# Low parts of the coming group's first norm: from VectorE to GpSimd

## The chip, the cores and the metric

One Trainium2 chip, and of it one core. Its engines work side by side and meet only at semaphores: TensorE (PE, matrix products; its weight loads are listed as PEld), VectorE (DVE), ScalarE (ACT), GpSimd (POOL) and the DMA queue that SyncE (SP) feeds. The metric is the device time of one execution in microseconds. Lower is better.

## The reference, cut to what matters

One decoder layer on 128 sequences of 128 tokens with 256 features, all in fp32:

```python
x = x + attn(layernorm(x))                    # softmax over a banded, sigmoid-weighted score; one head
x = x + xattn(layernorm(x), ctx, ctx)         # mLSTM-like: 8 heads, decay from a cumulative log-sigmoid, head norm
x = x + ffn(layernorm(x))                     # 256 -> 1024 -> 256, gelu, with adapter terms built from tokens
```

In the first of the three the layer-normed input is projected by one folded matrix for queries and keys and by another for the values. Only this first norm is touched here.

## The kernel before, in words

The 128 sequences are worked off in 32 groups of four (`G = 4`, 512 tokens). The stages of a group are spread over several steps of one software pipeline. In step `it` the kernel works on the first norm and projection of group `it + 1` ("coming", steps -1 to 30), on the self-attention of group `it` ("own", 0 to 31), on the cross-attention of group `it - 1` ("cross", 1 to 32) and on the FFN of group `it - 2` ("ffn", 2 to 33). Step -1 is part of the setup. Steps 2 to 30 are one hardware loop; the others are written out. A full step has all four stages.

Within a step the order on each engine is that of the program text, written by hand; nothing reorders it. An engine takes one instruction after another and stops at a wait for a semaphore. Each result has a counter of its own (`xn1h_ok`, `xn1l_ok`, ...), which the producer raises and the consumers wait for.

Precision: TensorE multiplies rounded fp32 (`F32R`). To keep precision an operand is split into a rounded high part and the rest, a low part: `xn1h` is the rounded copy of the transposed norm `xn1T`, and `xn1l` is `xn1T - xn1h`. Both are 128 x 2 x 512, worked in two halves (`KD = 2`). They lie in the same memory as `xn3h` and `xn3l`, so the trace calls them by those names.

The end of a full step, engine by engine:

- TensorE: transposes the coming group's `xn1` (`turn_xn1`, L1223), turns the fourth sequence's heads (`turn_h(3)`, L1513), then `down(2)` (L1460) and its adapter product (L1479), then `project`: products with `xn1h` (L1243, L1250), a wait for `xn1l_ok`, products with `xn1l` (L1255 into four banks, L1260 into two), then `down(3)` and its adapter product (L1479, bank UA). The next step begins with the transposes of `xn3` (L1223 into QQ and DD), which wait for the norm's output `xn_ok[2]`.
- ScalarE: copies `xn1T` out of PSUM (L648), takes the root for the head norm (L830, L831), copies `xn1h` (L666, two halves), then waits for TensorE to finish the projection and copies `V` (L672) and the first half of `qT` (L687), then the logarithm and root for the two norms of the step (`ln_root`, L632 and L633, fed by `ve`), then the second half of `qT`.
- VectorE: sums of the last sequences' heads (L1109, L1112, L1114), the clamp of their denominators (L1165 to L1167), the head norm's root by one Newton step (L1173 to L1176, on `hrs`), the scaling of all heads (`Ng`, L1180), the two low parts (L903, in `xn1_low`), the residual sum `x3` (L1187, in the tile `xg`), the statistics (L858), mean and variance (L865 to L871, `ve`), a wait for the root, the Newton step (L876 to L879), and the application of the norm (L887, four times `x3`, four times `x2`).
- GpSimd: in each step `vc` (L595, L601), `xb` (L605), `xg` (L612), and one product of the heads with their weights for each of the four sequences (L618, `Ng` from `HT`), each behind VectorE's `cd_ok` (L1112).

Of the kernel before, what the change touches and what calls it, by code (L numbers as in the profile page):

```python
# [27 lines left out]
F32 = mybir.dt.float32  # L28
# [3 lines left out]
ALU = mybir.AluOpType  # L32
# [7 lines left out]
KD = D // P  # L40
# [80 lines left out]
def build(nc, x, ctx_in, W_qkv, b_qkv, W_proj, b_proj, Wi_w, Wi_b, Wf_w, Wf_b, gn_w, gn_b,  # L121
# [4 lines left out]
    COMING = Stage(-1, NG - 2)  # L126
# [5 lines left out]
    with ctx:  # L132
        def sb(name, shape, dt=F32):
            return ctx.enter_context(nc.sbuf_tensor(name, shape, dt))
# [6 lines left out]
        def per_step(name, stage, per):  # L141

            c = Counter(sem(name), stage, per, 0 if stage is COMING else 1)
            if stage is not COMING:
                opened.append(c)
            return c

        def run(engine, step, chain=None, end=NG - 1):

            for it in range(FIRST_LOOPED):  # L150
                step(it)
            with engine.Fori(FIRST_LOOPED, end) as it:
                step(it)
                if chain is not None:
                    chain.end(LOOPED)
            for it in range(end, LAST + 1):
                step(it)
# [39 lines left out]
        xn1T = sb("xn1T", [P, KD, N])  # L197
# [49 lines left out]
        xn1h, xn1l = xn3h, xn3l  # L247
# [104 lines left out]
        xn1T_ok = per_step("xn1T_ok", COMING, 2)  # L352
# [12 lines left out]
        xn1h_ok = per_step("xn1h_ok", COMING, KD)  # L365
        xn1l_ok = per_step("xn1l_ok", COMING, KD)
# [158 lines left out]
        def _(pool):  # L525
# [64 lines left out]
            def step(it):  # L590
                if CROSS.on(it):
                    pool.wait_ge(ctx_loaded.h, ctx_loaded.at(it, 0))
                    pool.wait_ge(ve_ok.h, ve_ok.at(it, 1))
                    heads = vc[:, :, :].rearrange("p b (h d) -> p (b h) d", h=HEADS)
                    pool.tensor_tensor(heads[:, :, 0:HD - 1], heads[:, :, 0:HD - 1],  # L595
                                       heads[:, :, HD - 1:HD].broadcast_to([P, G * HEADS, HD - 1]),
                                       ALU.subtract).then_inc(diff_ok.h, 1)
                    pool.wait_ge(diff_ok.h, diff_ok.at(it, 1))
                    last = heads[:, :, HD - 1:HD]
                    ones = one[:, 0:1].unsqueeze(1).broadcast_to([P, G * HEADS, 1])  # L600
                    pool.tensor_tensor(last, ones, ones, ALU.mult).then_inc(vc_ok.h, 1)  # L601

                if SELF.on(it):
                    pool.wait_ge(xb_loaded.h, xb_loaded.at(it, 16))
                    pool.tensor_tensor(xb[:, :, :], xb[:, :, :], cvp[:, :].unsqueeze(1).broadcast_to([P, G, D]),  # L605
                                       ALU.add).then_inc(xb_ok.h, 1)
                if CROSS.on(it):
                    pool.wait_ge(y_ok.h, y_ok.at(it, 1))
                    pool.wait_ge(x2_ok.h, x2_ok.at(it, 0))
                    pool.wait_ge(xn_ok[2].h, xn_ok[2].at(it, 0))  # L610
                    pool.wait_ge(xf_ok.h, xf_ok.at(it, 1))
                    pool.tensor_tensor(xg[:, :, :], x2[:, :, :], gnb_b[:, :].unsqueeze(1).broadcast_to([P, G, D]),  # L612
                                       ALU.add).then_inc(xg_ok.h, 1)
                if CROSS.on(it):
                    for b in range(G):
                        pool.wait_ge(HT_ok.h, HT_ok.at(it, b + 1))
                        pool.wait_ge(cd_ok.h, cd_ok.at(it, b + 1))
                        pool.tensor_tensor(Ng[:, b, :].rearrange("p (k n) -> p k n", k=2), HT[:, b % 2, :, 0:P],  # L618
                                           gnw_b[:, :].rearrange("p (k n) -> p k n", k=2), ALU.mult)\
                            .then_inc(ng_ok.h, 1)  # L620

            run(pool, step)


# [222 lines left out]
        def _(dve):  # L847
# [51 lines left out]
            def xn1_low(it):  # L899
                dve.wait_ge(up_mm.h, up_mm.at(it, KH))  # L900
                for c in range(KD):
                    dve.wait_ge(xn1h_ok.h, xn1h_ok.at(it, c + 1))
                    dve.tensor_tensor(xn1l[:, c, :], xn1T[:, c, :], xn1h[:, c, :].bitcast(F32), ALU.subtract)\  # L903
                       .then_inc(xn1l_ok.h, 1)
# [68 lines left out]
            def step(it):  # L973
                coming, own, cross, ffn = COMING.on(it), SELF.on(it), CROSS.on(it), FFN.on(it)
# [196 lines left out]
                if cross:  # L1171
# [7 lines left out]
                    heads = Ng[:, :, :].rearrange("p b (h d) -> p (b h) d", h=HEADS)  # L1179
                    normed = v.mark(dve.tensor_tensor(heads, heads, hrs[:, :].unsqueeze(2).broadcast_to(  # L1180
                        [P, G * HEADS, HD]), ALU.mult))
                if coming:
                    xn1_low(it)
                if cross:
                    dve.wait_ge(xg_ok.h, xg_ok.at(it, 1))
                    dve.wait_ge(v.h, v.upto(normed))
# [22 lines left out]
                if isinstance(it, int):  # L1209
                    v.end()  # L1210

            run(dve, step, v)


# [416 lines left out]
```

## Time and profile before

| what | value |
|---|---|
| median of 3 executions | 1849.2 us (1847.55 to 1849.93) |
| the profiled execution, device time | 1848.03 us |
| its span in the trace | 1846.3 us |
| TensorE busy | 1772.4 us (96%), 14172 products |
| VectorE busy | 1331.0 us (72%) |
| ScalarE busy | 1151.9 us (62%) |
| GpSimd busy | 317.5 us (17%), 301 instructions |
| busy share of the DMA engines | 18.9% |

Shares are averages over the whole span. The fill (the first 130 us or so) and the last two steps are different from the 29 full steps between them. "Idle before, releaser" in a row is the time in which an engine did nothing ahead of an instruction, and what ended it.

### The profile page before, as it was taken

The numbers are of one execution on the slowest core, as the hardware profiler recorded it, in microseconds if no ns is written. First come the engines' busy times: TensorE is split into PE (matmuls) and PEld (weight loads), VectorE is DVE, ScalarE is ACT, GpSimd is POOL, SyncE is SP. The second block draws the span as 40 slices with busy tenths as digits, with TensorE's granted clock in tenths as the row PEclk, the third lists the DMA queues.
The fourth block names the chain that finished last, engine by engine and source line by source line (L and its number), as shares of the span: only waits on it lengthen the run. The fifth ranks groups of instructions, "written<-read, shape, count | busy, mean of one in ns | idle before, by whom it ended". The sixth has DMA issues, their size and how long they took to land.

```text
span 1846.3 us, 44235 instructions
## 1 busy us (share of the span) xinstructions
PE 1772.4 (96%) x14172; PEld 1377.2 (75%) x14172; DVE 1331.0 (72%) x3869; ACT 1151.9 (62%) x2634; POOL 317.5 (17%) x301
## 2 busy tenths in 40 slices
PE   5669999999999999999999999999999999999897
PEld 4557777877777787777777777777877777777675
DVE  4677777777777777777777777777777777777752
ACT  1456766666676666667666667666666776666552
POOL 2011211111221111122111212211111221112110
PEclk8889999999999999999999999999999999999998
DMA  5111212221121222112122211212221211221100
GB/s 135 35 39 35 60 37 60 60 59 48 35 60 37 60 60 59 47 37 60 37 60 60 59 38 46 59 38 60 60 58 32 53 49 48 60 60 40 23 15 26
DMA packets 222639, 92.35 MB, mean 50 GB/s; under 512 B 150785, under 2 KB 222082, under 8 KB 222610
## 3 DMA queue, kind: packets, MB, share of 16 engines
q1 hardware_dynamic: 222610, 91.99, 18.9%
q8 instruction: 15, 0.25, 0.1%
q14 instruction: 14, 0.11, 0.0%
HBM read 70.71 MB, written 16.78 MB: 47 GB/s over the span
## 4 chain that ended last, share of the span: by engine, by line
PE 93%; DVE 4%; ACT 1%; issue 1%; DMA 0%; SPq 0%; DVEq 0%; ACTq 0%
PE UA L1460 11%; PE TA L1460 6%; PE UB L1398 6%; PE GT L1460 5%; PE TB L1398 5%; PE PV L1398 5%; PE UA L1423 3%; PE GT L1471 3%; PE TA L1360 3%; PE QQ L1223 3%; PE TA L1398 3%; PE UA L1398 3%; PE DD L1223 2%; PE PV L1506 2%; PE QQ L1491 2%; PE UB L1506 2%
## 5 line engine op out<-in xcount | busy, mean ns | idle before, releaser
L1099 DVE TENSOR_TENSOR C<-qT,QKs 128x512 f32<-128x512 f32 x256 | 178.3, 716 | 181.4 <-ACT qT L759 178.6
L1460 PE MATMUL UA<-W2f,hs_all 128*128 128x256 f32 x1024 | 231.5, 379 | 0.0
L1460 PEld LDWEIGHTS UA<-W2f,hs_all 128*128 128x128 f32 x1024 | 194.4, 190 | 30.5 <-issue 0.2
L618 POOL TENSOR_TENSOR Ng<-HT,gnw_b 128x256 f32<-128x256 f32 x128 | 93.2, 728 | 506.8 <-DVE cden L1112 502.3
L595 POOL TENSOR_TENSOR vc<-vc 128x992 f32<-128x992 f32 x32 | 58.9, 1842 | 632.6 <-DVE ve L871 631.9
L612 POOL TENSOR_TENSOR xg<-x,gnb_b 128x1024 f32<-128x1024 f32 x32 | 75.4, 2356 | 298.2 <-DVE nmx L1065 281.7
L1460 PE MATMUL TA<-W2f,hs_all 128*128 128x256 f32 x512 | 120.8, 379 | 0.0
L1460 PE MATMUL GT<-W2f,hs_all 128*128 128x256 f32 x512 | 115.7, 379 | 0.0
L672 ACT ACTIVATE V<-QQ 128x260 f32<-128x260 f32 x32 | 12.4, 388 | 159.5 <-PE QQ L1255 159.5
L1460 PEld LDWEIGHTS GT<-W2f,hs_all 128*128 128x128 f32 x512 | 94.9, 190 | 11.6
L1460 PEld LDWEIGHTS TA<-W2f,hs_all 128*128 128x128 f32 x512 | 94.9, 190 | 11.3
L740 ACT ACTIVATE QKs<-DD 128x512 f32<-128x512 f32 x64 | 38.3, 599 | 95.8 <-PE DD L1423 95.8
L704 ACT ACTIVATE xn3T<-QQ 128x512 f32<-128x512 f32 x32 | 19.1, 597 | 105.8 <-PE QQ L1223 105.8
L1023 DVE COPY acs<-DD 32x256 f32<-32x256 f32 x32 | 13.2, 411 | 99.3 <-PE DD L1356 99.3
L1423 PEld LDWEIGHTS UA<-xn2T,ctxT 32*128 32x128 f32 x512 | 63.3, 190 | 26.5 <-issue 12.7
L605 POOL TENSOR_TENSOR xb<-xb,cvp 128x1024 f32<-128x1024 f32 x32 | 75.9, 2373 | 30.0 <-DMA xb<-x 17.8
L1423 PE MATMUL UA<-xn2T,ctxT 32*128 32x128 f32 x512 | 75.6, 288 | 3.3 <-ACT QKs L740 2.2
L1223 PE MATMUL QQ<-ident,xn 128*128 128x128 f32 x380 | 62.4, 288 | 14.8 <-DVE xn L887 13.4
L1423 PE MATMUL GT<-xn2T,ctxT 32*128 32x128 f32 x512 | 75.7, 288 | 0.0
L1423 PE MATMUL QQ<-xn2T,ctxT 32*128 32x128 f32 x512 | 75.6, 288 | 0.0
L1423 PE MATMUL DD<-xn2T,ctxT 32*128 32x128 f32 x512 | 75.6, 288 | 0.0
L759 ACT ACTIVATE qT<-DD 128x512 f32<-128x512 f32 x128 | 73.8, 577 | 2.5 <-DVE C L1099 1.4
(384 smaller groups left out, 5277.8 us busy)
## 6 DMA issues: line engine op xcount, KB each, us to landing
xin<-x SPq DMA_DIRECT2D x32, 512.0 KB, 4.4
xb<-x SPq DMA_DIRECT2D x32, 512.0 KB, 4.1
blocks<-ctx SPq DMA_DIRECT2D x256, 64.0 KB, 2.0
vc<-ctx SPq DMA_DIRECT2D x32, 512.0 KB, 3.6
out<-ot SPq DMA_DIRECT2D x32, 512.0 KB, 3.2
Ev<-xn SPq DMA_DIRECT2D x512, 1.0 KB
hs_all<-L_ffn_W SPq DMA_DIRECT2D x4, 512.0 KB, 9.0
E<-xn SPq DMA_DIRECT2D x128, 16.0 KB
```

The lines of the kernel that those rows point to most:

```text
L595: pool.tensor_tensor(heads[:, :, 0:HD - 1], heads[:, :, 0:HD - 1], heads[:, :, HD - 1:HD].broadcast_to([P, G * HEADS, HD - 1]), ALU.subtra ...
L605: pool.tensor_tensor(xb[:, :, :], xb[:, :, :], cvp[:, :].unsqueeze(1).broadcast_to([P, G, D]), ALU.add).then_inc(xb_ok.h, 1)
L612: pool.tensor_tensor(xg[:, :, :], x2[:, :, :], gnb_b[:, :].unsqueeze(1).broadcast_to([P, G, D]), ALU.add).then_inc(xg_ok.h, 1)
L618: pool.tensor_tensor(Ng[:, b, :].rearrange("p (k n) -> p k n", k=2), HT[:, b % 2, :, 0:P], gnw_b[:, :].rearrange("p (k n) -> p k n", k=2), ...
L759: act.activation(dx[hf], DB[hf][:, :], ACT.Exp)\
L1099: dve.tensor_tensor(C[:, b % 2, :, half], dx[hf].rearrange("p (h i) -> p h i", h=HEADS), QKs[:, b, :, half], ALU.mult)\
L1223: ins = pe.transpose(banks[c][:, b * S:(b + 1) * S], src[:, b, c * P:(c + 1) * P], ident[:, :])
L1360: ins = pe.matmul(TAB[0][:, b * S:(b + 1) * S], qT[:, k, b * S:(b + 1) * S], xn1T[:, k, b * S:(b + 1) * S], start=(k == 0), stop=(k == 1))
L1398: pe.matmul(UP[i][:, :], w[:, k, hc * P:(hc + 1) * P], xt[:, k, :], start=(w is W1h and xt is xn3h and k == 0), stop=False)
L1423: ins = pe.matmul(QKB[r][:, (2 * b + f) * P:(2 * b + f + 1) * P], ctxT[lane, f, tok], xn2T[lane, f, tok], start=True, stop=True)
L1460: ins = pe.matmul(OB[b][:, 0:D], hs_all[:, k, b * S:(b + 1) * S], W2f[:, k, :], start=(i == 0), stop=(i == KH - 1))
L1506: ins = pe.matmul(bank[q:q + 32, (h // 4) * P:(h // 4 + 1) * P], vc[:, b, HD * h:HD * h + HD], C[:, b % 2, h, :], start=True, stop=True)
```

## The change

The two subtractions `xn1l = xn1T - xn1h` of every step with a coming group leave VectorE's program (where they stood between the scaling of `Ng` and the sum `x3`) and become GpSimd's last work of the step, behind the fourth sequence's head product. On GpSimd they wait for `xn1T_ok` and `xn1h_ok`, half by half, and raise the same counter `xn1l_ok` as before. Shape, operands and buffers stay the same. VectorE's wait for `up_mm` ahead of them goes with them; ScalarE's copy to `xn1h` has that wait already. The setup's call for group 0 (`xn1_low(-1)`) stays on VectorE.

```diff
@@ gpsimd, step(it) @@
                     for b in range(G):
                         ...
                             .then_inc(ng_ok.h, 1)
+                if COMING.on(it):
+                    for c in range(KD):
+                        pool.wait_ge(xn1T_ok.h, xn1T_ok.at(it, c + 1))
+                        pool.wait_ge(xn1h_ok.h, xn1h_ok.at(it, c + 1))
+                        pool.tensor_tensor(xn1l[:, c, :], xn1T[:, c, :], xn1h[:, c, :].bitcast(F32), ALU.subtract)\
+                            .then_inc(xn1l_ok.h, 1)
@@ vector, step(it) @@
                     normed = v.mark(dve.tensor_tensor(heads, heads, hrs[:, :].unsqueeze(2).broadcast_to(
                         [P, G * HEADS, HD]), ALU.mult))
-                if coming:
-                    xn1_low(it)
                 if cross:
                     dve.wait_ge(xg_ok.h, xg_ok.at(it, 1))
```

## Rows read from the trace of the kernel before

**Rows 1.** Busy time by stretch: from:to, length, busy (x instructions) by engine, clock, DMA

```profile
core 0: us, PE busy (x) PEld busy (x) DVE busy (x) ACT busy (x) POOL busy (x), PEclk, DMA share, GB/s
100.00:1000.00 900.00, 890.29 (x7188) 692.68 (x7188) 674.37 (x1979) 589.73 (x1356) 157.81 (x132) 0.99 0.19 51
```

**Rows 2.** Waits of TensorE and VectorE: us in total, times, longest

```profile
PE QQ L1223 <- DVE xn L887: 13.4, 4, 5.5
...
DVE nt L876 <- ACT rs L633: 31.9, 34, 6.6
```

**Rows 3.** Timeline of VectorE at the end of step 18: start, duration, instruction

```profile
1035.70 0.17 DVE L1112 TENSOR_TENSOR cden<-cden,HT 128x8 f32<-128x8 f32 x1
1035.94 0.42 DVE L1114 TENSOR_REDUCE v<-sq 128x8 f32<-128x256 f32 x1
1036.40 0.38 DVE L1165 TENSOR_SCALAR cden<-cden 128x32 f32<-128x32 f32 x1
...
1038.45 0.19 DVE L1176 TENSOR_TENSOR hrs<-hrs 128x32 f32<-128x32 f32 x1
1038.67 1.23 DVE L1180 TENSOR_TENSOR Ng<-Ng,hrs 128x1024 f32<-128x1024 f32 x1
1039.81 1.29 DVE L903 TENSOR_TENSOR xn3l<-xn1T,xn3h 128x512 fp32r<-128x512 f32 x2
1041.02 1.22 DVE L1187 TENSOR_TENSOR xg<-Ng,xg 128x1024 f32<-128x1024 f32 x1
...
1044.43 0.17 DVE L871 TENSOR_TENSOR ve<-ve,half_gap 128x8 f32<-128x8 f32 x1
...
1046.26 1.78 DVE L887 TENSOR_SCALAR xn<-xg,mean,rs 128x256 f32<-128x256 f32 x4
```

**Rows 4.** Timeline of ScalarE at the end of step 18

```profile
1037.65 0.58 ACT L666 ACTIVATE xn3h<-QQ 128x512 fp32r<-128x512 f32 x1
1038.13 0.59 ACT L666 ACTIVATE xn3h<-DD 128x512 fp32r<-128x512 f32 x1
...
1044.30 0.69 ACT L687 ACTIVATE qT<-TA,cq 128x512 f32<-128x512 f32 x1
1044.88 0.20 ACT L632 ACTIVATE lv<-ve 128x8 f32<-128x8 f32 x1
```

**Rows 5.** Timeline of TensorE at the end of step 18

```profile
1042.67 0.40 PE L1255 MATMUL QQ<-Wvh,xn3l 128*128 128x260 f32 x2
...
1048.01 0.59 PE L1479 MATMUL UA<-Ev,gT 128*128 128x256 f32 x2
1048.44 0.60 PE L1223 MATMUL QQ<-ident,xn 128*128 128x128 f32 x4
```

**Rows 6.** Timeline of GpSimd at the end of step 18

```profile
1036.01 0.73 POOL L618 TENSOR_TENSOR Ng<-HT,gnw_b 128x256 f32<-128x256 f32 x1 [0.99 <-DVE cden L1112]
```

**Rows 7.** Two lines over the whole run: ns min/median/max, first and last start

```profile
L618 POOL TENSOR_TENSOR Ng<-HT,gnw_b x128: 722/728/738, 104.8 to 1794.0; 128x256 f32<-128x256 f32 x128
...
L1028 DVE TENSOR_TENSOR em<-acs x32: 278/279/2071, 86.6 to 1767.1; 32x128 f32<-32x128 f32 x32
```

**Rows 8.** Timeline of step 1, GpSimd and VectorE

```profile
86.16 2.34 POOL L605 TENSOR_TENSOR xb<-xb,cvp 128x1024 f32<-128x1024 f32 x1
86.58 2.07 DVE L1028 TENSOR_TENSOR em<-acs 32x128 f32<-32x128 f32 x1
...
125.10 0.17 DVE L876 TENSOR_TENSOR nt<-rs 128x8 f32<-128x8 f32 x1 [2.28 <-ACT rs L633]
```

**Rows 9.** Timeline of the end of step 30, GpSimd, VectorE and TensorE

```profile
1685.90 1.84 POOL L595 TENSOR_TENSOR vc<-vc 128x992 f32<-128x992 f32 x1 [0.36 <-DMA vc<-ctx]
...
1685.19 0.38 DVE L1165 TENSOR_SCALAR cden<-cden 128x32 f32<-128x32 f32 x1
...
1686.58 1.20 DVE L1173 TENSOR_TENSOR hrs<-hrs 128x32 f32<-128x32 f32 x1 [0.22 <-ACT hrs L831]
...
1695.83 1.76 DVE L887 TENSOR_SCALAR xn<-xg,mean,rs 128x256 f32<-128x256 f32 x4
...
1696.81 0.59 PE L1479 MATMUL UA<-Ev,gT 128*128 128x256 f32 x2
1697.85 0.63 PE L1223 MATMUL QQ<-ident,xn 128*128 128x128 f32 x4 [0.44 <-DVE xn L887]
```

## The prediction

> **What bounds the kernel now.** I read the page first, for the busy shares: TensorE's is by far the highest. By the table of stretches it is busy for 890.3 of 900 us from 100 to 1000 us, at a granted clock of 0.99 of the full one, 2.4 GHz [rows 1]. The waits by engine, taken over the whole run, show what is left: TensorE waited for the norm's output (`xn`, L887) four times in all, 13.4 us together [rows 2], and all four lie in the fill and the last steps. The same view cut to 137 to 1680 us, steps 2 to 29, lists no wait of TensorE at all. So in those steps time is lost only if something makes TensorE wait that doesn't today, and nothing is gained by making another engine faster.
>
> Then I read the timeline of one steady step (step 18; its bounds follow from L1165, which comes at 1036.40 there and at 1685.19 in step 30, 54.07 us a step). VectorE ends its step with one chain: four small operations on `hrs`, the head scaling `Ng` (1.23 us), the two low parts (1.29 us as a pair; they start at 1039.81 and the next one at 1041.02, so they cost 1.21 us), the sum `x3`, its statistics, `ve` [rows 3]. ScalarE turns `ve` into `rs`, VectorE applies it (L887), TensorE turns the result over. How tight is this?
> - The low parts: ready at 1041.10. TensorE starts their first product at 1042.67 [rows 3, 5]: 1.57 us to spare.
> - `ve`: ready at 1044.60 (1044.43 + 0.17). ScalarE's queue reaches the logarithm at 1044.88, because `V` and the first half of `qT` are copied ahead of it [rows 3, 4]: about a quarter of a microsecond to spare.
> - `xn`: the four applications of `x3` end at 1048.04, and TensorE turns them over at 1048.44, 0.43 us behind the start of the adapter product, with no idle time shown [rows 3, 5].
>
> **What the change removes.** VectorE loses 1.21 us ahead of `x3`. By itself this is worth nothing in steps 2 to 29: `ve` would come 1.21 us earlier and wait for ScalarE's place in its queue (1044.88), so `rs` and everything behind it stays where it is. That alone would give 1848 us for the profiled execution.
>
> **What it adds.** Two subtractions of 128x512 on GpSimd. No row shows that shape there. Its 128x256 product takes 0.728 us (the median of 128), its 128x1024 sum 2.34 us [rows 7, 8]. Of the way from 256 to 1024 elements, 512 is a third: 0.728 + (2.34 - 0.728)/3 = 1.27 us. From below, 128x992 takes 1.84 us [rows 9], which in proportion is 0.95 us for 512. From above, two of the 256 ones make 1.46 us. I take 1.27: both inputs are plain rows, as in the 1024 one, while the 992 one reads one element over and over. That the output is rounded I take to cost nothing; no row of GpSimd's has such an output, and the bound from above stands for it.
>
> The rows have GpSimd at 2.3 ns an element at the long shape. The Trainium skill (GPSIMD Engine Reference, Performance versus the Vector engine) has 4497 ns for a two-input add of 2048 fp32 elements; in proportion that would be an estimate of 1.12 us for 512, and by it the sum below would come to about 1858 us instead of 1867.
>
> When do they run? GpSimd's last head product starts at 1036.01 and is over at 1036.74 [rows 6]. The rounded halves arrive at 1038.23 and 1038.72 [rows 4]. GpSimd starts 0.14 us behind a signal (L1112 ends at 1035.87, its product starts at 1036.01 [rows 3, 6]), so the first starts at 1038.37, and both take until 1040.9. Nothing of its own is queued behind them until the next step's `vc`, except in step 30. TensorE's need at 1042.67 leaves 1.7 us. Were this all, the change would be free.
>
> **What they collide with.** It is not all. In step 1 GpSimd adds 128x1024 from 86.16 to 88.50 us; VectorE's `em` operation, 0.279 us in the median of 32, is issued at 86.58 and takes 2.07 us: it ends at 88.65, 0.15 us behind GpSimd [rows 7, 8]. The same with `cden` (L1165): issued at 1036.40, it takes 0.38 us, and ends at 1036.78, just behind the product's 1036.74 [rows 3, 6]. So a VectorE operation with two SBUF inputs, or a fast one with one, stands still while GpSimd works. The reduction L1114, which runs beside the same product, keeps its 0.42 us [rows 3]; I take the statistics to be like it. The head scaling and the sum `x3` are of the blocked kind, and they are what VectorE has next.
>
> Worked out for step 18: GpSimd holds from 1038.37 to 1039.64; L1176 (issued at 1038.45) gets through in between and ends at 1039.68; the second holds to 1040.95. `Ng`, ready since 1038.67, then ends about 1.09 us later (its 1.23 less some 0.14 us of start-up that a blocked operation has behind it: `em`, 0.28 us alone, ended 0.15 us behind GpSimd), at 1042.04 instead of 1039.90: 2.14 us late, of which the removed 1.21 us comes off. **The chain is 0.93 us later than before**, 1.04 if `Ng` gets in front of the second subtraction and `x3` stands behind it. I take 1.0 us. With 0.95 us for one subtraction it would be 0.36 us, with 1.46 us 1.4 us.
>
> **What a late chain costs** the trace shows by itself. In step 30 the `vc` operation, free to run early because no group is coming, holds from 1685.90 to 1687.74, and VectorE's L1173 takes 1.20 us, where L1176, of the same shape, takes 0.19 us in step 18: the chain is 1.01 us late from there [rows 3, 9]. TensorE's adapter product stands at 1048.01 in step 18 and at 1696.81 here, 648.80 us on. The application starts at 1046.26 there and at 1695.83 here, which is 0.77 us late, and TensorE's turn at 1697.85 instead of 1697.24: **0.61 us lost for 1.01 us of lateness** [rows 3, 5, 9]. So 0.40 us are free (0.24 at ScalarE, 0.16 at TensorE) and the rest is paid in full.
>
> **The sum**, against the profiled execution of 1848.0 us (span 1846.3): 28 steps (2 to 29) by 0.61 us = 17.1 us. In step 30 `vc` (1.84 us) now stands behind the two subtractions and blocks `Ng` or `x3` for all of it: about 1.8 us beyond the 0.61 already there. Step 1: VectorE waits 2.28 us for `rs` [rows 8], which covers the delay; step 0 has no head scaling, and a wait of 6.6 us in the same place, the longest of its kind [rows 2]: nothing. Later steps have no coming group. 17.1 + 1.8 = 18.9, so 1866.9 us, say **1867**. The profiled execution lies 1.2 us under the median of the runs shown (1849.2), inside their spread of 2.4 us, so I leave it there. For what follows, a stalled step shifts every engine with it: the application is then 0.16 us later against TensorE than today, and I add nothing for that.
>
> **Rivals.**
> - *The low parts come last.* If VectorE's waiting operations go ahead each time, `Ng` runs 1039.72 to 1040.95 and `x3` to about 1042.1, and the second subtraction 1042.1 to 1043.4. The chain is then on time, but TensorE waits for `xn1l` at 1042.67, 0.7 us a step in 29 steps: 20 us, 1868 us. For it: no row shows who is served first when both wait. Against it: `x3` waits for a signal of `Ng`, and a GpSimd operation that is already waiting should get in there. The Trainium skill (SBUF — State Buffer, two separate sides) calls the shared ports an exclusive lock that whoever starts first keeps for the whole instruction; by that GpSimd can be the one that waits, which no row of this case shows.
> - *The hold is too short to matter.* From 0.40 us of lateness down it costs nothing. That needs 0.97 us or less for one subtraction, about the proportion of the 992 one, or a blocked `Ng` that overlaps more than I think. Then nothing is lost but in step 30: 1848 to 1851 us, no change.
> - *VectorE's relief counts.* Faster by 0.2% takes 3.7 us, 0.13 us in each of 28 steps, and no wait of TensorE there is recorded that VectorE could shorten. Only step 30's 0.44 us [rows 9] is there to be had. It would take waits of 0.2 us a step hidden in the modelled ends of products: 28 x 0.2 is 5.6 us, so 1842 us.
> - *Losses that add up.* VectorE, later at the start of the next step too, makes TensorE wait a second time, at `Z` or at the low parts of `xn3`, or the subtractions take 1.46 us: 1.0 us a step, 1877 to 1880 us.
>
> **The numbers.** The forecast has 0.62, low parts last 0.10, hold too short 0.13, VectorE's relief 0.03, losses that add up 0.12. 0.2% is 3.7 us, about what a measurement here can tell from no change. Slower: 0.62 + 0.10 + 0.12 = 0.84; same 0.13; faster 0.03. Range: from 1853 (a hold near the lower bound) to 1878 us (1.46 us for one subtraction: 0.98 us in 28 steps and some 2 us in step 30). The forecast's own range, by 0.93 to 1.1 us of lateness, is 1864 to 1870.
>
> **What the changed profile would show.** L903's pair gone from the steps; GpSimd with two subtractions of about 1.27 us from 0.14 us behind `xn3h`; `Ng` or L1176 stretched to over a microsecond; `ve` about 1 us later against the adapter product; a new wait of TensorE, L1223 for L887, in about 29 steps, and none at L1255. I am wrong if `Ng` keeps its 1.23 us, if GpSimd's own operations get longer instead (then L1255 waits), or if TensorE's turn keeps its 0.43 us behind the adapter.

## The result, and the profile after

| kernel | median | runs | ratio to before, 95% interval |
|---|---|---|---|
| before | 1849.57 us (1847.55 to 1850.10) | 4 | |
| after | 1869.10 us (1867.91 to 1870.12) | 4 | 1.011 (1.0098 to 1.0122) |

The change makes the kernel 1.1% slower. The profiled executions lie 21.2 us apart: 1869.23 against 1848.03 us, spans 1867.5 against 1846.3 us.

The page and the table of stretches look almost as before: TensorE's busy share is 95%, VectorE's busy time has risen by 28.5 us although work was taken from it, GpSimd's by 80.2 us. That a lightened engine gets busier is the first sign: its instructions stand still while they count as busy.

```profile
PE 1779.2 (95%) x14172; PEld 1375.8 (74%) x14172; DVE 1359.5 (73%) x3807; ACT 1155.0 (62%) x2634; POOL 397.7 (21%) x363
```

The waits of TensorE from 137 to 1700 us, where before there was none:

```profile
PE QQ L1227 <- DVE xn L893: 12.9, 28, 0.5
```

Twenty-eight waits, one for each step from 2 to 29, at the turn of the norm. Line numbers of TensorE are 4 higher than in the rows of before, those of VectorE and ScalarE 6. Now the end of step 18. VectorE, which answers to [rows 3]:

```profile
1047.17 0.38 DVE L1171 TENSOR_SCALAR cden<-cden 128x32 f32<-128x32 f32 x1
...
1049.22 1.26 DVE L1182 TENSOR_TENSOR hrs<-hrs 128x32 f32<-128x32 f32 x1
1050.51 2.24 DVE L1186 TENSOR_TENSOR Ng<-Ng,hrs 128x1024 f32<-128x1024 f32 x1
1052.79 1.23 DVE L1191 TENSOR_TENSOR xg<-Ng,xg 128x1024 f32<-128x1024 f32 x1
...
1056.21 0.17 DVE L877 TENSOR_TENSOR ve<-ve,half_gap 128x8 f32<-128x8 f32 x1
...
1057.81 1.76 DVE L893 TENSOR_SCALAR xn<-xg,mean,rs 128x256 f32<-128x256 f32 x4
```

GpSimd ([rows 6]) and ScalarE ([rows 4]):

```profile
1046.78 0.73 POOL L618 TENSOR_TENSOR Ng<-HT,gnw_b 128x256 f32<-128x256 f32 x1 [0.99 <-DVE cden L1118]
1049.15 2.53 POOL L625 TENSOR_TENSOR xn3l<-xn1T,xn3h 128x512 fp32r<-128x512 f32 x2 [1.64 <-ACT xn3h L672]
```

```profile
1055.03 0.69 ACT L693 ACTIVATE qT<-TA,cq 128x512 f32<-128x512 f32 x1
1056.41 0.21 ACT L638 ACTIVATE lv<-ve 128x8 f32<-128x8 f32 x1 [0.70 <-DVE ve L877]
```

TensorE ([rows 5]):

```profile
1053.40 0.40 PE L1259 MATMUL QQ<-Wvh,xn3l 128*128 128x260 f32 x2
...
1058.74 0.59 PE L1483 MATMUL UA<-Ev,gT 128*128 128x256 f32 x2
1059.81 0.65 PE L1227 MATMUL QQ<-ident,xn 128*128 128x128 f32 x4 [0.47 <-DVE xn L893]
```

Read in order: GpSimd starts 0.14 us behind the first rounded half and works from 1049.15 to 1051.68. VectorE's last small operation takes 1.26 us instead of 0.19, the head scaling 2.24 us instead of 1.23. Measured from L1171 (L1165 before), `x3` starts 5.62 us later than it; before it was 4.62 us. The chain is 1.00 us late. ScalarE, which had to be waited for before, now waits 0.70 us itself. The low parts are in time (1051.68 against 1053.40). TensorE's turn (the transposes of the norm's output, L1227) starts 1.07 us behind its adapter product instead of 0.43: 0.64 us lost. The wait is recorded as 0.47 us only, since the row of the product in front runs on, by the model, for 0.16 us after its successor could have started. From L1171 in step 2 to L1171 in step 30 a step takes 54.705 us; before it took 54.062. What is said at the start, that the engines meet only at semaphores, is thus too strong: no semaphore stands between `Ng` and the subtractions, and `Ng` still takes 1.01 us more beside them.

Step 30, GpSimd, VectorE and TensorE ([rows 9]):

```profile
1705.63 2.53 POOL L625 TENSOR_TENSOR xn3l<-xn1T,xn3h 128x512 fp32r<-128x512 f32 x2 [1.64 <-ACT xn3h L672]
1708.12 2.82 POOL L595 TENSOR_TENSOR vc<-vc 128x992 f32<-128x992 f32 x1
1711.02 1.11 POOL L601 TENSOR_TENSOR vc<-one 128x32 f32<-128x32 f32 x1
...
1707.00 2.24 DVE L1186 TENSOR_TENSOR Ng<-Ng,hrs 128x1024 f32<-128x1024 f32 x1
1709.28 2.75 DVE L1191 TENSOR_TENSOR xg<-Ng,xg 128x1024 f32<-128x1024 f32 x1
...
1715.23 0.59 PE L1483 MATMUL UA<-Ev,gT 128*128 128x256 f32 x2
1717.81 0.63 PE L1227 MATMUL QQ<-ident,xn 128*128 128x128 f32 x4 [1.99 <-DVE xn L893]
...
1718.71 3.58 PE L1364 MATMUL TA<-xn1T,qT 128*128 128x128 f32 x16
```

Here both sides wait by turns. `Ng` gets in behind the second subtraction, `vc` waits for it and takes 2.82 us instead of 1.84, `x3` waits for `vc` (2.75), and GpSimd's next small operation waits for `x3` (1.11 us; 0.25 in the median of the 32 steps of before). TensorE's turn comes 2.58 us behind the adapter product; before it was 1.04. Behind that gap of 2 us the scores (L1364) take 3.58 us instead of the 1.95 of before:

```profile
1698.75 1.95 PE L1360 MATMUL TA<-xn1T,qT 128*128 128x128 f32 x16
```

The table of stretches of the change says why: TensorE's granted clock fell. It was 1.00 of 2.4 GHz up to and in the gap, and 0.59 on the mean of the 4 us behind it, most of which were thus at the lower level of 1.2 GHz.

```profile
1716.00:1718.00 2.00, 0.19 (x2) 0.22 (x3) 2.00 (x6) 0.00 (x0) 0.00 (x0) 1.00 0.00 0
1718.00:1722.00 4.00, 4.00 (x24) 4.00 (x22) 3.30 (x10) 2.06 (x4) 0.00 (x0) 0.59 0.30 99
```

The account: 28 x 0.643 = 18.0 us in the steps, 1.5 us at step 30's turn, 1.6 us by the clock behind it, and 0.4 us in the fill, where the turn of step 1 comes at 128.33 instead of 127.90 (as much later as the low products in front of it, 122.84 against 122.42, so it has nothing to do with the norm). That makes 21.5 us, of 21.2 measured; step 31 is 0.27 us shorter than before (54.59 against 54.86, from L1171 to L1171), and why isn't shown.

### The profile page after: what moved, and what is told of

Read it like the earlier page. It is cut to its first block, busy times and chain, and to the rows that moved or that the text cites. A ratio compares the mean times of both kernels' runs of the same rounds, so it can differ in the third digit from the quotient of the medians.

```text
span 1867.5 us, 44295 instructions
## 1 busy us (share of the span) xinstructions
PE 1779.2 (95%) x14172; PEld 1375.8 (74%) x14172; DVE 1359.5 (73%) x3807; ACT 1155.0 (62%) x2634; POOL 397.7 (21%) x363
## 4 chain that ended last, share of the span: by engine, by line
PE 72%; DVE 20%; ACT 4%; issue 3%; DMA 0%; SPq 0%; DVEq 0%; ACTq 0%
PE UA L1464 6%; PE TA L1464 6%; PE UB L1402 5%; PE TB L1402 5%; PE PV L1402 5%; DVE Ng L1186 4%; PE UA L1427 3%; PE TA L1364 3%; PE GT L1475 3%; PE QQ L1227 3%; DVE xn L893 3%; PE TA L1402 3%; PE UA L1402 3%; PE DD L1227 2%; DVE xg L1191 2%
## 5 line engine op out<-in xcount | busy, mean ns | idle before, releaser
L625 POOL TENSOR_TENSOR xn3l<-xn1T,xn3h 128x512 fp32r<-128x512 f32 x62 | 78.3, 1282 | 88.8 <-ACT xn3h L672 88.8
L1227 PE MATMUL QQ<-ident,xn 128*128 128x128 f32 x380 | 63.9, 292 | 29.2 <-DVE xn L893 27.8
L1227 PEld LDWEIGHTS QQ<-ident,xn 128*128 128x128 f32 x380 | 41.0, 143 | 54.7 <-issue 52.6
```

The costliest lines, as they stand in the source:

```text
L625: pool.tensor_tensor(xn1l[:, c, :], xn1T[:, c, :], xn1h[:, c, :].bitcast(F32), ALU.subtract)\
L1227: ins = pe.transpose(banks[c][:, b * S:(b + 1) * S], src[:, b, c * P:(c + 1) * P], ident[:, :])
```

## The experiments

Twelve kernels ran. Nine are made from the kernel before; those of experiments 6 and 7 and the second of 8 are made from the change.

**1. Only take away.**

```diff
-                if coming:
-                    xn1_low(it)
...
-                pe.wait_ge(xn1l_ok.h, xn1l_ok.at(it, KD))
+                pe.wait_ge(xn1l_ok.h, KD)
```

> The kernel before, with VectorE's pair of low parts simply left out of the steps and nothing put on GpSimd: TensorE multiplies whatever lies in the low part's memory, so the low part of the first norm is not computed. It isolates what the change takes away. Theory (relief is worth nothing, because TensorE waits for nothing in the steps and the logarithm has its place behind the copies of V and qT): 1849 us, within 2 us of before; the pair's 1.21 us show up as longer idle time before L876 on VectorE. Rival (VectorE's relief counts): 0.13 us or more a step, 1843 to 1845 us.

Measured: 1848.48 us (10 runs), ratio 1.0001 (0.9991 to 1.0011). The relief is worth nothing by itself. VectorE's idle time before L876, in step 18:

```profile
1046.83 0.17 DVE L876 TENSOR_TENSOR nt<-rs 128x8 f32<-128x8 f32 x1 [1.82 <-ACT rs L633]
```

Before, the wait in this place was 0.75 us; the 1.07 us saved are spent waiting for ScalarE.

**2. Only add.** The same two subtractions a second time, on GpSimd, into a spare tile.

```diff
+                if COMING.on(it):
+                    for c in range(KD):
+                        pool.wait_ge(xn1h_ok.h, xn1h_ok.at(it, c + 1))
+                        pool.tensor_tensor(spare[:, c, :], xn1T[:, c, :], xn1h[:, c, :].bitcast(F32), ALU.subtract)\
+                            .then_inc(spare_ok.h, 1)
...
+                    pe.wait_ge(spare_ok.h, spare_ok.at(it, 2))
```

> The kernel before with VectorE's pair kept, and the same two subtractions done a second time on GpSimd into a spare tile, at the place where the change puts them. It isolates what the change adds. Theory (GpSimd's hold blocks VectorE): VectorE's chain is about 2.1 us late instead of 1.0, the low parts are ready at 0.5 us behind TensorE's need, and the norm 1.2 us behind it: 1.7 us a step in 29 steps, about 50 us, 1895 to 1903 us. Rival (engines don't disturb each other, and the loss came from the low parts being GpSimd's): no change, 1849 us.

Measured: 1895.90 us (4 runs), ratio 1.0259 (1.0242 to 1.0276), 47 us more. The waits of TensorE from 137 to 1680 us:

```profile
PE QQ L1231 <- DVE xn L895: 22.4, 27, 0.8
PE QQ L1265 <- DVE xn3l L911: 9.7, 27, 0.4
```

Both waits that were expected are there, and none on GpSimd. A step takes 55.71 us, 1.65 us more than before (1.7 expected). What costs is GpSimd's presence and not whose result it is.

**3 and 4. The size of the hold.** One subtraction of 128x512, and one of 128x256. The edits shown here and in experiment 5 are the part on GpSimd; the spare tile, its counter and TensorE's wait for it are as in experiment 2.

```diff
...
+                    pool.wait_ge(xn1h_ok.h, xn1h_ok.at(it, 1))
+                    pool.tensor_tensor(spare[:, 0, :], xn1T[:, 0, :], xn1h[:, 0, :].bitcast(F32), ALU.subtract)\
+                        .then_inc(spare_ok.h, 1)
...
```

In the smaller kernel the operation is

```diff
+                    pool.tensor_tensor(spare[:, 0, 0:D], xn1T[:, 0, 0:D], xn1h[:, 0, 0:D].bitcast(F32), ALU.subtract)\
+                        .then_inc(spare_ok.h, 1)
...
```

> The kernel before with one subtraction of 128x512 added on GpSimd into a spare tile, from the first rounded half on. Theory (0.40 us of lateness are free and the rest is paid in full): the chain is 1.04 us late, as in the change, so 0.64 us a step, 18 us, and some 2 us more around step 30: 1867 to 1870 us, the same as the change though only half as much is done on GpSimd. Rival (the loss is in proportion to GpSimd's added time): half of what the added pair cost (47 us), 1872 us or more.

> The same with a subtraction of 128x256 (0.73 us). Theory: Ng starts 0.5 us late, of which 0.1 us is paid: 3 us in 28 steps and up to 3 us around step 30, 1850 to 1855 us. Rival (proportion to GpSimd's added time): 0.73/2.54 of the added pair's 47 us, 13 us, 1862 us.

Measured: 1867.90 us (ratio 1.0107, 1.0091 to 1.0122) and 1851.95 us (1.0022, 1.0013 to 1.0031). Steps 2 to 30:

| on GpSimd, VectorE's pair kept | its time a step | step, us | lost a step |
|---|---|---|---|
| nothing (before) | 0 | 54.06 | |
| 128x256 | 0.73 us | 54.17 | 0.11 us |
| 128x512 | 1.28 us | 54.70 | 0.64 us |
| 128x512, twice | 2.52 us | 55.71 | 1.65 us |

The first 0.73 us cost 0.11, the next 0.55 cost 0.53, the next 1.24 cost 1.01. This is a line with a threshold, as a margin that is used up first gives, and no proportion. Measured by the start of `x3` in step 18 the chain is 0.45, 1.00 and 2.03 us late in the three kernels. Less the 0.40 us that are free this gives 0.05, 0.60 and 1.63 us, against 0.11, 0.64 and 1.65 us lost. The small one in step 18, VectorE and GpSimd:

```profile
1041.87 0.63 DVE L1183 TENSOR_TENSOR hrs<-hrs 128x32 f32<-128x32 f32 x1
...
1041.73 0.73 POOL L626 TENSOR_TENSOR spare<-xn1T,xn3h 128x256 fp32r<-128x256 f32 x1 [1.57 <-ACT xn3h L673]
```

`hrs`, 0.19 us alone, ends 0.04 us behind GpSimd, at 1042.50.

**5. A GpSimd that only writes.**

```diff
+                    pool.wait_ge(xn1h_ok.h, xn1h_ok.at(it, 1))
+                    pool.tensor_tensor(spare[:, 0, 0:1].bitcast(F32), one[:, :], one[:, :], ALU.mult)
+                    for c in range(5):
+                        ins = pool.memset(spare[:, c, 1:N].bitcast(F32), 0.0)
+                    ins.then_inc(spare_ok.h, 1)
...
```

> The kernel before with about as long a GpSimd work at the same place, but made of five memsets of 128x511 (some 0.5 us each, 2.4 us together) behind one product of a single column, so it writes SBUF and reads next to nothing. It asks what of GpSimd's work blocks VectorE. Theory A (the blocked VectorE operations need what GpSimd reads through): no operation of VectorE is stretched, 1849 us, within 2 us. Theory B (any work of GpSimd blocks them): Ng late by 1 to 2 us, some 30 to 45 us lost, 1880 us or more.

Measured: 1849.28 us (10 runs), ratio 1.0001 (0.9992 to 1.0011). GpSimd and VectorE in step 18:

```profile
1039.81 2.39 POOL L628 MEMSET spare<- 128x511 f32 x5
...
1039.82 0.19 DVE L1185 TENSOR_TENSOR hrs<-hrs 128x32 f32<-128x32 f32 x1
1040.04 1.23 DVE L1189 TENSOR_TENSOR Ng<-Ng,hrs 128x1024 f32<-128x1024 f32 x1
```

2.39 us of GpSimd work beside the same operations, and none is stretched. So it is not GpSimd's being busy that blocks VectorE. What the memsets lack is a read of SBUF; they are another operation as well, and no run here tells the one from the other. The Trainium skill (SBUF — State Buffer, two separate sides) says that VectorE's operations with two SBUF inputs contend only with a GpSimd operation that reads SBUF; the trace agrees, with `Ng` at 1.23 us here and 2.24 us in the change.

**6. Half of the change.** Against the change: GpSimd takes half 0, VectorE keeps half 1 ahead of `x3`.

```diff
-                    for c in range(KD):
+                    for c in range(1):
...
+                if coming:
+                    xn1_low(it, range(1, KD))
```

> The change for the first half only: GpSimd subtracts half 0, VectorE keeps half 1 in its old place. Theory: GpSimd holds 1.28 us, so Ng is 1.04 us late, of which 0.6 us come off for the half that VectorE no longer does: the chain is 0.43 us late, just about what is free (0.40 us). 0.03 us a step: 1850 us, with up to 4 us more in step 30. Rival (the loss is in proportion to the work moved): half of 20 us, 1859 us.

Measured: 1852.39 us (10 runs), ratio 1.0020 (1.0010 to 1.0030). TensorE in step 18:

```profile
1049.49 0.59 PE L1485 MATMUL UA<-Ev,gT 128*128 128x256 f32 x2
1050.02 0.65 PE L1229 MATMUL QQ<-ident,xn 128*128 128x128 f32 x4
```

The turn is 0.53 us behind the adapter product, 0.10 us late and not 0.03; a step takes 54.17 us. Half the work moved costs 0.11 us a step, a sixth of the 0.64 us of the whole.

**7. The low parts last.** Against the change:

```diff
+                    pool.wait_ge(x3_ok.h, x3_ok.at(it, 1))
                     for c in range(KD):
```

> The change with GpSimd's two subtractions held back until x3 is done, so that they don't meet Ng or x3. It prices the rival in which the low parts come last. Theory: Ng has its 1.23 us again and the chain is early, the statistics are not blocked, but the low parts are ready at 41.3 + 2.5 = 43.8 us on step 18's scale while TensorE needs them at 42.67: a new wait at L1259 of 1.1 to 1.2 us a step, 32 to 35 us, 1882 to 1885 us. Rival (statistics too are blocked by GpSimd's hold): the chain is late as well and the loss is above 40 us.

Measured: 1888.69 us (4 runs), ratio 1.0222 (1.0205 to 1.0239), 40 us: mechanism as expected, price 5 us above. GpSimd, VectorE, TensorE:

```profile
1063.92 2.55 POOL L626 TENSOR_TENSOR xn3l<-xn1T,xn3h 128x512 fp32r<-128x512 f32 x2 [4.65 <-DVE xg L1192]
...
1063.73 1.41 DVE L865 BATCH_NORM_STATS2 stat<-xg 128x6 f32<-128x256 f32 x4
1065.17 0.17 DVE L872 TENSOR_TENSOR mean<-stat 128x8 f32<-128x8 f32 x1
1065.26 1.24 DVE L873 TENSOR_TENSOR half_gap<-stat 128x8 f32<-128x8 f32 x1
...
1066.52 0.51 PE L1260 MATMUL QQ<-Wvh,xn3l 128*128 128x260 f32 x2 [1.17 <-POOL xn3l L626]
```

The statistics keep their 1.41 us beside GpSimd; the operations with two SBUF inputs behind them don't (1.24 instead of 0.16), but the chain has time for that here, since TensorE's wait at L1260 comes first. A step takes 55.50 us, 1.44 more: the recorded 1.17 us and again what the row of the product in front hides, 0.17, and 0.1 us of a slower restart (0.51 instead of 0.40 us for the pair).

**8. `vc` held back**, in the kernel before and in the change.

```diff
                     pool.wait_ge(ctx_loaded.h, ctx_loaded.at(it, 0))
+                    pool.wait_ge(x3_ok.h, x3_ok.at(it, 0))
```

> The kernel before with one wait more: GpSimd's vc waits for x3 of the step before, so that it can't meet VectorE's chain in steps 30 and 31, where no coming group holds it back. Nothing else changes, and in the other steps x3 is long done by then. Theory: step 30 loses its wait of 0.61 us and step 31's chain its blocked L1173 (1.05 us), so some 1.5 us less, 1847 to 1848 us, under what the timing can tell; the rows show it: L1173 at 0.19 us in all 32 steps. Rival (the early vc is worth more, as a later one delays the products with vc): 1 to 2 us slower.

> The changed kernel with the same wait: vc waits for x3 of the step before. It separates what step 30 adds from what the 28 steps cost. Theory: step 30 is then like the others (0.64 us instead of 2.15 us), TensorE's clock doesn't fall behind its wait there (1.6 us), step 31 loses its blocked L1179: some 4 us less than the change, 1864 to 1866 us; the 28 steps keep their 0.64 us each. Rival (the early vc costs nothing): 1869 us.

Measured: 1845.04 us against 1848.39 (11 and 27 runs), ratio 0.9983 (0.9974 to 0.9992), and 1866.64 us (4 runs), 1.0096 (1.0079 to 1.0113). In the first TensorE's wait behind step 30 is gone and the one behind step 31, 5.47 us before, is

```profile
1749.70 1.09 PE L1224 MATMUL QQ<-ident,xn 128*128 128x128 f32 x4 [4.46 <-DVE xn L888]
```

These are 0.61 and 1.01 us, as expected; the spans differ by 2.4 us and the medians by 3.3, which is more than the two explain: the 28 full steps are 0.8 us shorter together, where TensorE waits for nothing before or after, and the fill is 0.7 us longer. What makes the rest isn't shown. In the second the turn behind step 30 comes 1.42 us behind the adapter product, not 1.07: `vc` now starts right behind `x3` and stretches one of the small operations behind the statistics.

```profile
1711.69 1.84 POOL L596 TENSOR_TENSOR vc<-vc 128x992 f32<-128x992 f32 x1 [2.47 <-issue]
...
1713.03 0.53 DVE L872 TENSOR_TENSOR mean<-stat 128x8 f32<-128x8 f32 x1
...
1717.71 0.63 PE L1228 MATMUL QQ<-ident,xn 128*128 128x128 f32 x4 [0.82 <-DVE xn L894]
...
1718.61 1.95 PE L1365 MATMUL TA<-xn1T,qT 128*128 128x128 f32 x16
```

Behind this shorter wait the scores keep their 1.95 us, and the granted clock is 1.00 from 1712 to 1722 us. Against the change, steps 30 and 31 take 4.0 us less, as expected (2.8 and 1.2). The profiled executions lie only 2.7 us apart (spans 1864.8 and 1867.5) and the medians 2.5, since the fill is 0.7 us and the rest 0.5 us longer, so the time itself missed the expected 1864 to 1866 us by a little.

**9. Could the relief be worth anything?** The kernel of experiment 1, with ScalarE's order changed.

```diff
                     evac_xn1h(it, (QQ, DD))
-                    keep_v(it)
-                    evac_qT(it, 0)
                 if own or cross:
                     ln_root(slice(1 if own else 2, 3 if cross else 2), norms_ve_ok, norms_rs0_ok, it)
                 if coming:
+                    keep_v(it)
+                    evac_qT(it, 0)
                     evac_qT(it, 1)
```

> As the kernel with the pair left out (the low part of the first norm is not computed), and ScalarE's logarithm and root for the two norms moved ahead of the copies of V and qT, so that nothing holds the earlier norm back. It asks whether the 1.2 us that VectorE is relieved of could be worth anything at all. Theory (TensorE has no idle time there): the norm's output comes over 1 us earlier and TensorE turns it over no earlier, 1849 us, within 2 us. Rival (hidden waits of TensorE): 1843 to 1846 us.

Measured: 1841.72 us (6 runs) against 1849.04, ratio 0.9966 (0.9953 to 0.9978). **This expectation missed**: 7 us faster, not 0. Where? The 28 steps from 2 to 30 take 1513.41 us against 1513.74 before, so they gained nothing, as expected. But from step 1 to step 2 it takes 53.05 us against 57.00. TensorE at the turn behind step 1, before and here, and the clock in the stretch behind it:

```profile
127.90 1.11 PE L1223 MATMUL QQ<-ident,xn 128*128 128x128 f32 x4 [3.42 <-DVE xn L887]
```

```profile
123.75 0.65 PE L1221 MATMUL QQ<-ident,xn 128*128 128x128 f32 x4 [0.97 <-ACT qT L687]
```

```profile
128.00:133.00 5.00, 5.00 (x42) 4.68 (x43) 2.73 (x8) 2.17 (x4) 0.00 (x0) 0.70 0.27 83
```

```profile
123.50:129.00 5.50, 5.25 (x53) 4.76 (x54) 4.19 (x15) 3.36 (x8) 0.00 (x0) 1.00 0.35 100
```

In step 1 TensorE has no FFN to do and does wait for the norm, and pays again when its clock has fallen behind the wait (0.70 instead of 1.00). There an earlier norm counts: 2.45 us of waiting and 1.5 us of clock. What TensorE waits for last here is ScalarE's second half of `qT`, which now stands behind the root, and no longer the norm. Another 0.6 us is step 30's wait. Of the 8.0 us between the spans 3.1 are left; 1.7 of them lie ahead of step 1, where the edit has no part, and 1.4 in the last two steps, and I have no cause for these.

**10 and 11. What the runs point to.** The kernel before with ScalarE's new order alone, and with `vc` held as well; the whole computation in both.

> The kernel before (whole computation, low parts on VectorE) with only ScalarE's order changed: the logarithm and root for the two norms go ahead of the copies of V and qT. Theory (the 7 us that the kernel without low parts gained from this order lie in the fill, not in the steps): TensorE's wait of 3.42 us at the turn behind step 1 shrinks by about 1.2 us less than there, as VectorE still does the pair: 2 to 4 us less than before, 1845 to 1847 us, and a step stays at 54.07 us. Rival (the gain came with the relief): no change, 1849 us. Rival (V and qT, copied later, stall TensorE at the turn in every step): slower.

> The same together with vc held until x3 of the step before: a version with the whole computation that the runs so far point to. Theory: the two gains lie in different steps (1; 30 and 31) and add up: 4 to 6 us less than before, 1843 to 1845 us. Rival (they share a wait): no faster than with vc held alone, 1845 to 1846 us.

Measured: 1845.09 us (11 runs), ratio 0.9983 (0.9974 to 0.9992), and 1841.98 us (5 runs), ratio 0.9963 (0.9950 to 0.9977), against 1848.08. The second beats both kernels, by 0.4% and 1.5%. In the first, step 1 to step 2 takes 53.76 us instead of 57.00, a full step 54.05, and TensorE waits 1.21 us instead of 3.42. So 3.2 of experiment 9's 4.0 us in this place come from ScalarE's order alone, and 0.7 us need VectorE's relief too:

```profile
124.39 0.21 ACT L632 ACTIVATE lv<-ve 128x8 f32<-128x8 f32 x1 [5.91 <-DVE ve L871]
```

```profile
127.70 0.65 PE L1223 MATMUL QQ<-ident,xn 128*128 128x128 f32 x4 [1.21 <-DVE xn L887]
```

## Why the prediction held, and where it didn't

- **TensorE bounds the steps, relief is worth nothing.** Held: experiment 1, 1.0001. It was said of steps 2 to 29, and stays true there even with ScalarE's order changed (experiment 9).
- **The price of a subtraction.** 1.27 us forecast, 1.282 us measured (62 times, 1.271 to 1.286). A third of the way between 256 and 1024 elements was right; the proportion of the 992 one (0.95) was too low. The estimate of 1.12 us, in proportion from the 2048-element add of the Trainium skill (GPSIMD Engine Reference, Performance versus the Vector engine), was too low as well; the measured 1.282 us decide.
- **The collision.** Held, to the order within it: L1182 got through between the two subtractions, the second one went ahead of `Ng`. `Ng` ends 2.08 us late, 2.14 forecast.
- **The lateness of the chain.** 1.00 us forecast and measured, but partly by luck: 2.08 less 1.21 is 0.87. The missing 0.13 us is a term that I had left out. Before, `x3` had its input `Ng` done a low pair ago, and both the pair and `x3` started 0.08 to 0.09 us ahead of their predecessor's end; now `x3` starts 0.04 us behind the end of `Ng`, for whose signal it waits. With the pair the cover of that wait went as well, so taking the pair away saves 1.08 us and not 1.21. Experiment 1 shows the same without GpSimd: `x3` starts 3.54 us behind L1165 there, and 4.62 before.
- **0.61 us lost for 1.01 us of lateness.** 0.64 measured. It was read off step 30's own accident, and experiments 2 to 4 bear out the margin of 0.40 us and the full price beyond it.
- **Step 30.** The step that missed. "About 1.8 us beyond the 0.61 already there": 1.5 us at the turn, and 1.6 us for the clock behind it, 3.1 us together. I had priced the wait and not the clock that falls with a wait of 2 us.
- **Step 1 and step 0: nothing.** Held for the change: step 1's turn moved only as much as all that lies ahead of it.
- **The sum.** 18.9 us forecast, 21.2 measured between the profiled executions: 0.9 us from the size of a step's loss, 1.3 from step 30 and its clock, 0.4 from the fill, less 0.3 unexplained (in step 31).
- **The rival with the low parts last** did not come about: the low parts were ready at 1051.68 us, ahead of TensorE's need at 1053.40. Experiment 7 shows that late low parts would cost by a wait of TensorE at L1260, but it doesn't test the rival's 0.7 us a step, since it holds both subtractions back until `x3` is done and not one of them: hence its 1.44 us. That GpSimd can be the one that waits, which no row of before showed, step 30 shows with 2.82 us for `vc`.
- **VectorE's relief counts.** Its 0.03 was fair for the change. But the sentence that only step 30's wait "is there to be had" was too narrow. In step 1's turn 4.0 us lay open to whoever moves ScalarE's logarithm, 3.2 of them without any relief of VectorE (experiment 10) and 0.7 with it (experiment 9).

## What to carry to other kernels

Before giving GpSimd a two-input operation to relieve VectorE, look at what VectorE does at that time: its operations with two SBUF inputs stood still here while GpSimd's lasted (2.53 us for the pair, twice VectorE's 1.29), so a pair moved cost 2.1 us to save 1.1. What did not disturb VectorE in these runs was GpSimd's work beside statistics and reductions, and its memsets, which write without reading. A busy time that rises on the engine that was relieved is a sign of it, and an accident elsewhere in the trace, such as step 30's, may already hold the price of the delay.

## What the runs showed of the hardware

- VectorE and GpSimd, both reading two SBUF inputs, take turns: the one that stood still goes next. In step 30 `vc` took 2.82 us (1.84 alone), `x3` 2.75 (1.22 alone), the product of a few columns 1.11 (0.25 alone), one behind the other. In step 18 `Ng` was issued at 1050.51 us, some 0.1 us behind the start of the second subtraction (1051.68 less its 1.28 us), and stood until that was done.
- GpSimd's memsets, 2.39 us beside VectorE's two-input operations, disturbed none of them (`Ng` 1.225 us in the mean).
- TensorE's granted clock fell behind waits of 2 to 3.4 us (0.59 and 0.70 in the stretch behind), and stayed at 1.00 behind the wait of 0.47 us in step 18 of the change (from 1058 to 1064 us), of 0.82 us in step 30 of the change with `vc` held, and of 1.21 us in step 1 of experiment 10's first kernel (from 127.7 to 140 us). Over the whole execution the granted clock was 0.982 before and after, so the 28 short waits cost none to speak of.
